# Attention and feed-forward layer: queries and keys projected transposed and rotated without transposes, with a redrawn prologue

**Profile.** How to read it: one execution, slowest core, us unless ns; L and a number is a source line. 1 busy time by engine, 2 the same in 40 slices (tenths; PEclk the granted TensorE clock), 3 DMA queues, 4 the chain that set the end, 5 groups by cost and what they waited for, 6 DMA issues and landing times. The chain is left out here.

```text
span 804.2 us, 13930 instructions
## 1 busy us (share of the span) xinstructions
PE 699.6 (87%) x5328; PEld 515.1 (64%) x5328; DVE 560.9 (70%) x817; ACT 407.0 (51%) x574; POOL 308.1 (38%) x314
## 2 busy tenths in 40 slices
PE   4577487799998999997987996979999999999984
PEld 3455254365665656664654455768888988889884
DVE  5577345466776767678664463379899898998985
ACT  3632056467574766767565652444545354453522
POOL 5136357448574694842132421020404214041230
PEclk9796589799999999999899999799999999999996
DMA  4003916637367373736510501211021020210101
GB/s 139 1 4 123 147 24 163 104 98 173 105 175 139 96 199 104 201 86 172 129 53 5 213 24 66 65 53 27 7 73 52 26 78 0 78 35 19 52 1 53
DMA packets 48592, 67.62 MB, mean 84 GB/s; under 512 B 6232, under 2 KB 27224, under 8 KB 48536
## 3 DMA queue, kind: packets, MB, share of 16 engines
q1 hardware_dynamic: 48436, 66.74, 31.7%
q10 hardware_dynamic: 100, 0.13, 0.1%
...
## 5 line engine op out<-in xcount | busy, mean ns | idle before, releaser
L684 DVE TENSOR_REDUCE bmax<-mx_ps 128x8 f32<-128x1024 f32 (+1 forms) x150 | 183.5, 1223 | 127.0 <-PE mx_ps L918 126.5
L585 ACT ACTIVATE prob<-ex_ps 128x1024 f32<-128x1024 f32 x160 | 163.7, 1023 | 95.8 <-PE ex_ps L946 93.4
L450 POOL TENSOR_SCALAR_AFFINE_SELECT prob<-prob 128x512 f32<-128x512 f32 x128 | 81.7, 652 | 164.0 <-ACT prob L585 163.6
L1167 POOL TENSOR_TENSOR hm_l<-v_sb,hm_h 128x2048 fp32r<-128x2048 f32 x8 | 38.0, 4746 | 211.8 <-ACT hm_h L1221 211.8
L1444 PE MATMUL u_ps<-x1h,w_up_parts 128*128 128x512 f32 x256 | 91.3, 397 | 4.1 <-DVE v_sb L1293 4.1
L1444 PE MATMUL g_ps<-x1h,w_gate_parts 128*128 128x512 f32 x256 | 91.8, 399 | 1.4 <-DVE x1l L1284 1.4
L963 PE MATMUL pv_ps<-prob,v_sb 128*32 128x512 f32 (+3 forms) x1024 | 88.1, 465 | 0.0
L1207 ACT ACTIVATE qk_raw<-g_ps 128x512 f32<-128x512 f32 x64 | 37.8, 592 | 92.2 <-PE g_ps L1444 92.0
L903 PE MATMUL mx_ps<-mask_b,half_id 64*128 64x128 bf16 (+1 forms) x600 | 47.9, 240 | 26.2 <-DVE bmax L684 23.9
L903 PEld LDWEIGHTS mx_ps<-mask_b,half_id 64*128 64x128 bf16 x600 | 17.4, 95 | 78.4 <-DVE bmax L684 59.6
L1488 PE MATMUL d_ps<-wd_h,hm_h 128*128 128x256 f32 x224 | 63.3, 283 | 0.9 <-DVE hm_l L1361 0.4
...
## 6 DMA issues: line engine op xcount, KB each, us to landing
...
```

The costliest lines, as they stand in the source:

```text
L450: nc.gpsimd.affine_select(out=block, in_=block, compare_op=ALU.is_ge, fill=0.0, base=0, pattern=[[0, n], [1, P]], channel_multiplier=-1).t ...
L585: nc.scalar.activation(out, ex_ps[:], ACT.Exp).then_inc(ex_act, 1)
L684: nc.vector.tensor_reduce(out=out, in_=src, axis=AX.X, op=ALU.max).then_inc(mx_read, 1)
L1167: nc.gpsimd.tensor_tensor(hm_l[par][:, 0:4, :], h[0][:], hm_h[par][:, 0:4, :].bitcast(f32), ALU.subtract).then_inc(hm_ls[0], 1)
```

**Timings so far.**

| | us |
|---|---|
| three runs, median (lowest to highest) | 812.5 (811.11 to 817.47) |
| the profiled execution: its time | 805.91 |
| the profiled execution: its span in the trace | 804.2 |
| first exponential of the attention | 102.6 |
| last exponential of the attention ends | 478.6 |
| first product of the feed-forward phase | 501.7 |

**Task.**

```python
q = (x @ Wq.T).reshape(B, S, N_HEADS, HEAD_DIM).transpose(0, 2, 1, 3)   # k, v alike
x1 = q[..., 0::2]; x2 = q[..., 1::2]                                    # rotation of q and of k
rot = stack([x1 * cos - x2 * sin, x1 * sin + x2 * cos], axis=-1).reshape(q.shape)
scores = where(causal, q @ k.T / sqrt(HEAD_DIM), -inf)
x = layernorm(x + (softmax(scores) @ v) @ Wo.T)
h = sparsify_2to4(silu(x @ w_gate) * (x @ w_up))
x = layernorm(x + h @ w_down)
```

**Change tried.** For batches 1 to 7 queries and keys are projected the other way round: 128 weight columns are the stationary operand and all 512 tokens the moving one, so that the product is features by tokens at once. Each of the four tiles of a batch takes every second feature, so even and odd features of q, then of k, lie apart at the same partitions (`features` in the diff). ACT multiplies q by 1/4 as it evacuates (the old cosine and sine tables held that factor). POOL rotates with transposed tables `cosT`, `sinT` in twelve steps (`rope_transposed`), which PE makes once from table rows ("C"). The parts "T" are gone; ACT copies the high part from the rotated tile in SBUF (`high_part`), and DVE takes the low part in place (`low_part`), so that `part_l` is the rotated tile itself. Spills write eight rows of all 16 heads instead of sixteen rows of eight heads, and a stack's quarter waits for all of q and k.

Batch 0 keeps the old projection and rotation. The prologue alternates replicas with fills, starts with 40 bfloat16 warm-up products on PE, holds the rotation of batch 2 and the first five fills of batch 1 (the slots begin at 0), and places the rows of ones just ahead of ACT's copy of the maxima. The maxima's rows go out from ACT's queue, two transfers of two rows each per batch, and their transposes stand one slot earlier. The heads ("O") move two slots forward, "aT" five. The wait of POOL for batch 0's rotation ahead of `split_low(1)` is new. Renamed uses, a helper `part_at` and new semaphores are left out of the diff.

```diff
-    ("Wo", 1, 40), ("V", 0, -18), ("V", 1, -18), ("T", 0, -37), ("V", 2, -16), ("V", 3, -16), ("T", 1, -35),
-    ("O", 0, 25), ("O", 1, 27), ("O", 2, 27), ("O", 3, 28), ("T", 2, -31), ("T", 3, -31), ("QK", 0, -50),
-    ("QK", 1, -48), ("QK", 2, -46), ("QK", 3, -45), ("nm", 0, -4), ("aT", 0, 37), ("aT", 1, 37), ("Wo", 0, 39),
+    ("Wo", 1, 40), ("V", 0, -18), ("V", 1, -18), ("O", 0, 23), ("V", 2, -16), ("V", 3, -16), ("O", 1, 25), ("O", 2, 25),
+    ("O", 3, 27), ("QK", 0, -51), ("QK", 1, -50), ("aT", 0, 32), ("aT", 1, 32), ("QK", 2, -46), ("nm", 0, -5),
+    ("QK", 3, -43), ("Wo", 0, 39),
 ]
-T_PART = [0, 2, 1, 3]
 V_FIRST, V_LAST = 0, 3
 PV_FIRST_AT, PV_REST_AT = 3, 6
-ROPE_AT = [-49, -49, -48, -47, -47, -46, -45, -45, -44, -44, -43, -43]
+ROPE_AT = [-50, -50, -49, -48, -48, -47, -45, -42, -41, -41, -40, -40]
+HIGH_AT, LOW_AT = [-47, -45, -40, -39], [-46, -44, -38, -37]
+HIGH_2_AT, LOW_2_AT = [-40, -39, -38, -37], [-39, -38, -37, -36]
 SPLIT_AT = [-54, -53]
-QUARTER_AT = [-32, -30, -25, -20]
-ROPE_2_AT = [-4, -4, -4, -2, -2, -1, 0, 1, 2, 3, 4, 5]
-QUARTER_2 = [-31, -31, -25, -20]
...
+FIRST_FILLS = 5
+PROLOGUE = [
+    ("QK", 0, 0), ("QK", 0, 1), ("QK", 0, 2), ("QK", 0, 3), ("C", 0, 0), ("C", 0, 1), ("R", 0, 0), ("R", 0, 1), ("QK", 1, 0),
+    ("R", 0, 2), ("R", 0, 3),
+    ("F", 0, 0), ("R", 0, 4), ("QK", 1, 1), ("F", 0, 1), ("R", 0, 5), ("F", 0, 2), ("R", 0, 6), ("F", 0, 3), ("R", 0, 7),
+    ("H", 1, 0), ("F", 0, 4), ("V", 0, 0), ("V", 0, 1), ("QK", 1, 2),
+    ("F", 0, 5), ("R", 0, 8), ("QK", 1, 3), ("H", 1, 1), ("F", 0, 6), ("R", 0, 9), ("V", 0, 2), ("V", 0, 3), ("F", 0, 7),
+    ("R", 0, 10), ("F", 0, 8), ("R", 0, 11), ("F", 0, 9), ("H", 1, 2),
+    ("F", 0, 10), ("R", 0, 12), ("F", 0, 11), ("R", 0, 13), ("H", 1, 3), ("F", 0, 12), ("R", 0, 14),
+    ("F", 0, 13), ("R", 0, 15), ("F", 0, 14), ("QK", 2, 0),
+    ("F", 0, 15), ("QK", 2, 1), ("F", 0, 16), ("F", 0, 17), ("F", 0, 18), ("F", 0, 19), ("QK", 2, 2),
+    ("nm", 0, 0), *[("F", 1, f) for f in range(FIRST_FILLS)], ("QK", 2, 3),
+]
+PLACE_AT = [-4, -3]
 LN_AT = [47, 48]
-G_FROM, G_TO = -5, SLOTS * (B - 1) + 51
-WARM_FROM, WARM, WARM_END = SLOTS * (B - 1), 2, 24
+G_FROM, G_TO = 0, SLOTS * (B - 1) + 51
+WARM_FROM, WARM, WARM_END, WARM_UP = SLOTS * (B - 1), 2, 24, 40
...
+            return ex_ps if FILLS * b + f < FILLS + FIRST_FILLS and f % 2 else mx_ps
...
+        def rope_transposed(engine, nc_engine, b, n):
+            p, k = divmod(n, 6)
+            even, odd = qk_raw[:, 0, :], qk_raw[:, 1, :]
+            steps = 3 * NT * b + n
+            if k == 0:
+                wait_evacuated(engine, "QK", b, 2 * p)
+                if b == 1 and p == 0:
+                    engine.wait_ge(fourfold_s, NT)
+                    for i in range(2):
+                        wait_evacuated(engine, "C", 0, i)
+                elif b > 1:
+                    engine.wait_ge(spill[p], PER_SPILL * (b - 1))
+                nc_engine.tensor_tensor(qk_rot[:, 2 * p, :], even, cosT[:], ALU.mult).then_inc(rope, 1)
+            elif k == 1:
+                wait_evacuated(engine, "QK", b, 2 * p + 1)
+                engine.wait_ge(rope, steps - 1)
+                nc_engine.tensor_tensor(rope_s[:], odd, sinT[:], ALU.mult).then_inc(rope, 1)
+            elif k == 2:
+                engine.wait_ge(rope, steps)
+                nc_engine.tensor_tensor(qk_rot[:, 2 * p, :], qk_rot[:, 2 * p, :], rope_s[:],
+                                        ALU.subtract).then_inc(rope, 1)
+            elif k == 3:
+                nc_engine.tensor_tensor(qk_rot[:, 2 * p + 1, :], odd, cosT[:], ALU.mult).then_inc(rope, 1)
+            elif k == 4:
+                engine.wait_ge(rope, steps - 1)
+                nc_engine.tensor_tensor(rope_s[:], even, sinT[:], ALU.mult).then_inc(rope, 1)
+            else:
+                engine.wait_ge(rope, steps)
+                nc_engine.tensor_tensor(qk_rot[:, 2 * p + 1, :], qk_rot[:, 2 * p + 1, :], rope_s[:],
+                                        ALU.add).then_inc(rope, 1)
...
             def spill_part(b, i):
-                n = T_PART[i]
-                if i % 2 == 0 and b >= 3:
-                    for j in (i, i + 1):
+                a, odd = divmod(i, 2)
+                dst = (q_parts, k_parts)[a][b % 2]
+                high, low = [DH * e + DH // 2 * odd for e in ((1, 0), (0, 1))[a]]
+                if i == 0 and b >= 3:
+                    for j in range(NG):
                         sp.wait_ge(stack[b % 2][j], PER_STACK * ((b - 1) // 2))
-                dst = (q_parts, k_parts)[n // 2][b % 2, 8 * (n % 2):8 * (n % 2) + 8]
-                e_h, e_l = ((1, 0), (0, 1))[n // 2]
-                sp.wait_ge(qkT_h, NT * (b - 1) + i + 1)
-                sp.dma_start(dst[:, DH * e_h:DH * e_h + DH], part_h[:, i, :].bitcast(f32)).then_inc(spill[i // 2], 16)
-                wait_evacuated(sp, "T", b, i)
-                sp.dma_start(dst[:, DH * e_l:DH * e_l + DH], part_l[:, i, :].bitcast(f32)).then_inc(spill[i // 2], 16)
+                if b > 1:
+                    sp.wait_ge(qkT_h, NT * (b - 1) + i + 1)
+                    sp.dma_start(dst[:, high:high + DH // 2], part_h[:, i, :].bitcast(f32)).then_inc(spill[a], 16)
+                sp.wait_ge(qkT_l, NT * (b - 1) + i + 1)
+                sp.dma_start(dst[:, low:low + DH // 2], part_l[:, i, :].bitcast(f32)).then_inc(spill[a], 16)
             def fill_stack(b, j):
-                sp.wait_ge(spill[j // 2], PER_SPILL * b)
+                for a in range(2):
+                    sp.wait_ge(spill[a], PER_SPILL * b)
                 if b >= 2:
                     sp.wait_ge(ex_done, STEPS * (b - 2) + 5 * (j + 1))
                 hh = slice(2 * j, 2 * j + 2)
...
             split_high(1)
+            pool.wait_ge(rope, 3 * NT)
             split_low(1)
             for n in range(3 * NT):
-                rope_op(pool, nc.gpsimd, 1, n)
+                rope_transposed(pool, nc.gpsimd, 1, n)
+            split_high(2)
+            split_low(2)
             wait_made(pool, "R", 0, 15)
             nc.gpsimd.memset(v_sb[1][:], 1.0).then_inc(v_ones, 1)
-            split_high(2)
-            split_low(2)
+            for n in range(3 * NT):
+                rope_transposed(pool, nc.gpsimd, 2, n)
...
+            for a, table in enumerate((cos_sb, sin_sb)):
+                nc.scalar.activation(table_rows[:, a], table[:, :, 1, None, 0:DH:2].broadcast_to([P, NT, H, DH // 2]),
+                                     ACT.Copy).then_inc(tables, 1)
             def ev_qk(b, t):
                 wait_made(act, "QK", b, t)
-                if NT * b + t >= 2:
+                if b > 0 and t >= 2:
+                    act.wait_ge(rope, 3 * NT * b + (5, 4)[t - 2])
+                elif b > 1:
+                    act.wait_ge(rope, 3 * NT * (b - 1) + (11, 10)[t])
+                elif NT * b + t >= 2:
                     act.wait_ge(rope, 3 * (NT * b + t - 2) + 2)
-                nc.scalar.activation(qk_raw[:, t % 2, :], bank_of("QK", b, t)[:], ACT.Copy).then_inc(
-                    evacuated("QK", b, t), 1)
+                nc.scalar.activation(qk_raw[:, t % 2, :], bank_of("QK", b, t)[:], ACT.Copy,
+                                     scale=0.25 if b > 0 and t < 2 else 1.0).then_inc(evacuated("QK", b, t), 1)
+            def place_table(i):
+                wait_made(act, "C", 0, i)
+                nc.scalar.activation((cosT, sinT)[i][:], bank_of("C", 0, i)[:], ACT.Copy).then_inc(evacuated("C", 0, i), 1)
...
+            def high_part(b, i):
+                act.wait_ge(rope, 3 * NT * b + 3 * i + 3)
+                if b > 1:
                     act.wait_ge(spill[i // 2], PER_SPILL * (b - 1))
-                nc.scalar.activation(part_h[:, i, :], bank_of("T", b, i)[:], ACT.Copy).then_inc(qkT_h, 1)
+                nc.scalar.activation(part_h[:, i, :], qk_rot[:, i, :], ACT.Copy).then_inc(qkT_h, 1)
...
+            def place_maxima(b, e):
+                if e == 0:
+                    act.wait_ge(nm_h, b + 1)
+                else:
+                    wait_evacuated(act, "nm", b, 0)
+                if b >= 2:
+                    act.wait_ge(ex_done, STEPS * (b - 1))
+                act.dma_start(q_st[b % 2][ROWS_MAX + e:P:ROWS].bitcast(f32),
+                              (nmaxT_h, nmaxT_l)[e][:].bitcast(f32)).then_inc(nm_dma, 16)
+            def spill_first_high(i):
+                a, odd = divmod(i, 2)
+                high = DH * (1, 0)[a] + DH // 2 * odd
+                act.wait_ge(qkT_h, i + 1)
+                act.dma_start((q_parts, k_parts)[a][1][:, high:high + DH // 2],
+                              part_h[:, i, :].bitcast(f32)).then_inc(spill[a], 16)
...
+                    place_ones()
                     ev_nm(b)
-                    place_first_maxima()
-                if (op, i) == ("R", 15):
-                    place_ones()
-                if (op, b, i) == ("QK", 0, 3):
-                    for t in range(NT):
+                    for e in range(2):
```

(23 more changed lines are left out.)

127 lines of the change are left out of this document (53 added, 74 removed).

**Estimate beforehand.** PE was taken to bound batches 1 to 4, DVE and a transfer wait the prologue. Gains 18.7 + 9.8 + 12.7 + 1.5 = 42.7 off 805.9 give 763.2; with 6.6 us carried over, 770, range 750 to 793.

**After the run.** The kernel now needs 5.8% less time.

The changed kernel takes 768.3 us (median of four runs, 762.9 to 769.2) against 814.7 for the one before (811.1 to 817.5): a ratio of the means of 0.942, 95% interval 0.937 to 0.948, faster by 5.2 to 6.3%. The forecast was 770.

The account below looks back on a forecast made before the run.

Parts of the forecast that it names:

- The prologue: Up to the first exponential: it would run at about 84 instead of 102.6 us, gain 18.7, ends 10 and 25.
- ones and rotation on ACT's way to the maxima: Prologue's end: ACT issues the ones only after batch 2's third projection, awaiting five POOL steps; DVE idles 5.3 us.
- The 2.2 for POOL's wait: Prologue's head: POOL's subtraction waiting behind batch 0's rotation takes 2.2 us out of that rotation.
- Batch 0: First attention stage: 55.4 to 45.6 us, gain 9.8, as the 4.59 us DMA wait and batch 2's transposes go.
- Batches 1 to 4: Attention stages: 190.1 to 177.4 us, gain 12.7, ends 4 and 15.
- late maxima and the cold stretches behind them: Batches 1 to 4: the 7.7 us over four times batch 4 vanish as the maxima's rows go out earlier.
- The transposes: Batches 1 to 4: dropping them saves 2.2 us of PE per batch, 1.75 kept, 7.0 over four batches.
- DVE's floor takes their place: Rival, batches 0 to 4: DVE's exchange sets the slots, so the transposes' savings are not earned; 779 us, chance 0.10.
- The low parts and the lock: Batches 1 to 4: low parts cost 0.5 us a batch; DVE reading two SBUF tiles may exclude POOL's SBUF reads.
- The rival with 31 us: Loop: 24 low parts each wait up to a POOL rotation step, costing 31 us instead of 2; 799, chance 0.05.
- The strided weights: Rival, projections of batches 1 to 7: loading every second feature is slow; at 0.75 us a load 857, chance 0.05.
- Batches 5 to 7: Last attention batches: batch 5 loses the last transposes, gain 1.5, ends 3 gained and 3 lost.

Follow-up runs that it names:

- the pair of runs: Changed kernel with rows of ones issued earlier: 765.2 us, first exponential 83.19; changed kernel with eight dead products around batch 0's end: 765.1 us, first exponential 88.59.
- in blocks: Changed kernel with the prologue's replicas in blocks of four and fills in blocks of five: 783.0 us, first exponential at 103.2.
- the two profiles: Two profiled executions of the changed kernel itself, nothing edited: spans 760.8 and 765.9 us.
- the runs with SP's queue: Changed kernel with the maxima's rows back on SP as four transfers: 766.1 us; two more also crowd the stack fetches. Batches 1 to 4: 182.1, 181.0, 180.3 us.

**Why the prediction was right, and where it was not.**

*The prologue (18.7; 17.6 and 14.7 measured).* The large terms held: the first replica at 25.8 (26.2 forecast), DVE's busy time from there to the first exponential 45.1 (46.6), its idle time at the ones 6.45 (5.3). The small idle times did not: 2.4 us ahead of the first fill (4.8), 2.5 between there and the maxima (none), 2.4 for one more fill behind them. Of its mechanism, ones and rotation on ACT's way to the maxima, the ones are shown by the pair of runs, 5.4 us. The rotation is not: ACT's copy ahead of the ones starts at 69.48, and PE's projection before it ends at 69.44, as late as POOL's fifth step (69.34). The 2.2 for POOL's wait was mis-sized: 1.4. That POOL's copy of x would hold the rotation's start was wrong: the first step ran from 13.50 to 14.19, in 0.69 us, while that copy ran from 11.60 to 14.39; before, it had started at 14.15. The lower end, a gain of 10 without interleaving, stays untested: in blocks nothing was gained, but that run has a wait of its own. The difference between 85.0 and 87.9 in the two profiles goes with a half-clock stretch from 52.7 to 63.0 in the second, which no term had.

*Batch 0 (9.8; 11.6 and 10.4).* The DMA wait went, as said, and the cover of nine slots was ample; it survived a fetch 9.9 us later. PE's busy time fell by 6.6 us (43.13 to 36.54) at a higher clock, its idle time by 5.0; no run takes the stage's gain apart.

*Batches 1 to 4 (12.7; 9.3 and 10.6): the step that failed.* The prediction put 7.7 on late maxima and the cold stretches behind them, and let them go "from ACT's queue and not behind SP's stack fills", with an issue 2.4 us earlier. The runs give queue and count 0.7 of this, over batches 2 to 4. The four first scores had stood idle for 4.8 us in all, and that went because the rows land in under 2 us, as the runs with SP's queue show, where at three of the four switches they had taken 3 to 5; the cause of that is open. So the term came out by another way than the one stated. (The earlier issue, which ends 3.8 to 4.1 us ahead of the score after the change, would by an estimate from these times have covered two of the three slow landings and most of the third, had they stayed slow.) It also took for granted that all four batches reach the level of the best one. Batch 1 did not, for the clock: it stands 2.5 us over batches 2 to 4 in one profile and 1.2 in the other. The rest of the missing 3.4 is the level itself, which fell by 1.0 a batch (45.6 to 44.6) where 1.75 less 0.5 was forecast.

*The transposes (1.75 a batch; 1.5 to 1.6 by putting them back).* Right in kind and nearly in size. That DVE's floor takes their place is refuted for the slots in which they stood. It does bind elsewhere: PE idles 0.7 and 0.87 us behind two slots per batch, the one with a single piece of head transposes and the one with the maxima's transposes, as the count by slots had it.

*The low parts and the lock (0.5 a batch).* No run prices them alone; 1.5 to 1.6 for the transposes less the 1.0 by which the level fell leaves about 0.5 for all that the change added. Of 28, 21 take 0.68 us, four 0.84 to 0.86. The three long ones (1.64, 1.36, 1.08) stand in the prologue and at the start of batch 0, beside POOL's rotation steps; one inside a POOL step with one input is not longer:

```profile
39.05 1.29 POOL L340 TENSOR_TENSOR qk_rot<-qk_rot,rope_s 128x512 f32<-128x512 f32 x1
...
39.24 1.64 DVE L764 TENSOR_TENSOR qk_rot<-qk_rot,part_h 128x512 fp32r<-128x512 f32 x1
...
51.02 2.78 POOL L476 TENSOR_SCALAR xh<-xT_sb 128x1024 fp32r<-128x1024 f32 x1
...
52.86 0.68 DVE L764 TENSOR_TENSOR qk_rot<-qk_rot,part_h 128x512 fp32r<-128x512 f32 x1
```

The Trainium skill ("SBUF — State Buffer", Who interferes with whom) has any GpSimd instruction that reads SBUF hold such a DVE instruction. The rows agree for POOL's two-input steps (1.64 beside one) and not for its one-input step, inside which the low part ran in 0.68, as the first step of the rotation did in 0.69. The rival with 31 us fell because, from batch 3 on, no low part meets a rotation step at all.

*The strided weights.* Refuted, 194 ns; even at a step of four the price was 0.4 us a batch. The estimate from above, 0.75 us, is over twice the 0.31 of a load with a step of four.

*Batches 5 to 7.* 3.7 and 2.2 for a forecast of 1.5. Batch 5 took 46.8 in the second profile, as before the change: its 3.8 in the first went with the clock (1.00 there, 0.89 in the second).

The errors, 1.1 and 3.4 on the one side, 1.8 and 3.5 (batches 5 to 7 and what follows) on the other, nearly cancelled, and that is luck: the sum was nearer than its terms, and in the second profile it is 38.3 for the 42.7 of the forecast.
